# A kernel of routed low-rank layers: 120 columns of z ride along with the router's second product, bias rows come by DMA, x arrives in four pieces

### What is the reference?

```python
base = einsum('btd,od->bto', x, W)
logits = einsum('btd,ed->bte', x, Wr) + one_hot(language) * 5.0
topw, topi = top_k(logits, 2);  gates = sum(one_hot(topi) * softmax(topw))
h = einsum('btd,erd->bter', x, A)
y = base + 2.0 * einsum('bter,bte,eor->bto', h, gates, B)
z = einsum('bsd,od->bso', y, V) + b
u = einsum('bsd,edr->ebsr', y, C)
m = einsum('ebsr,ero,e->bso', u, G, p)
gamma = minimum(0.5 * norm(z) / (norm(m) + 1e-06), 1.0)
out = x + z + gamma * m
```

### Which lines change?

The router's weights and M now stand side by side in one tile, MR: for each block of 128 rows the router's low part, its high part, then M's high part, then M's low part. The router's second matmul (low part of x) takes the high part of the weights and the 120 columns of M behind it, 256 columns in all. z's own product of x's low part with M's high part then takes the other 392 columns. The 120 columns of each tile are copied out of PSUM by ScalarE and added by GpSimd to rows of the bias, which a DMA has written for all 8 tiles into the room of the weights that are no longer needed. x arrives and is split in 4 pieces instead of 2, with M's banks 0 to 3 before the split of half 1. u's high and low part of half 1 are made earlier in the engines' order. `gt` and `u` take the room of `fold`.

```diff
@@ -36,6 +36,8 @@
     HL = 136
     E = HL - ER
     R = ER // E
+    RIDE = 120
     LANG_AT, P_AT = KC * HL, KC * HL + NT
     assert D == O == HALF == 512 and ER == P and FC * P == W
...
@@ -43,6 +45,7 @@
     Q = P // BLK
     HI, LO = 0, 1
+    CHUNKS = (slice(0, KC // 2), slice(KC // 2, KC))
     PRODUCTS = ((HI, HI), (HI, LO), (LO, HI))
...
@@ -88,22 +92,22 @@
-        bias_b = sb("bias_b", [P, O], F32)
         fold = sb("fold", [P, KC, 2, 2 * W], F32R)
-        route = sb("route", [P, KC, 2, HL], F32R)
         x0 = sb("x0", [P, 2, KC, HALF], F32R)
-        M = sb("M", [P, FC, 2, W], F32R)
-        gt = sb("gt", [P, 2, 2, HALF], F32R)
+        MR = sb("MR", [P, FC, 2 * HL + 2 * W], F32R)
+        gt = fold[:, 0].rearrange("p s c -> p (s c)")[:, 0:4 * HALF].rearrange("p (h s c) -> p h s c", h=2, s=2)
+        u = fold[:, 1].rearrange("p s c -> p (s c)")[:, 0:4 * HALF].rearrange("p (h s c) -> p h s c", h=2, s=2)
-        u = sb("u", [P, 2, 2, HALF], F32R)
...
@@ -125,8 +129,12 @@
+        z_ride = sb("z_ride", [P, NT, RIDE], F32)
+        fold_room = fold_f[:].rearrange("p k c -> p (k c)")
+        z_bias = fold_room[:, 0:NT * O].rearrange("p (t o) -> p t o", t=NT)
-        square = fold_f[:, 0:2, 0:O]
+        square = fold_room[:, NT * O:(NT + 2) * O].rearrange("p (i o) -> p i o", i=2)
         norm2 = sb("norm2", [P, NT, 2], F32)
...
@@ -196,6 +206,12 @@
         def by_block(tokens):
             return tokens.rearrange("p (t i c) -> p i t c", t=HT, c=BLK)
+        ROUTE_LO, ROUTE_HI = MR[:, 0:KC, 0:HL], MR[:, 0:KC, HL:2 * HL]
+        def M_part(b, part, cols):
+            at = 2 * HL + part * W
+            return MR[:, b, at + cols.start:at + cols.stop]
         @block.sync
         def _(sp):
             def piece(k, cols):
...
@@ -209,10 +225,13 @@
             for k in range(2, KC):
                 sp.dma_start(fold_f[:, k, :], piece(k, slice(0, 2 * W))).then_inc(fold_in[k], 16)
             sp.dma_start(route_f[:], route_in).then_inc(route_landed, 16)
-            sp.dma_start(x0_f[:], x_0).then_inc(x0_in, 16)
-            sp.dma_start(x1_f[:], x_1).then_inc(x1_in, 16)
+            for i, chunks in enumerate(CHUNKS):
+                sp.dma_start(x0_f[:, chunks], x_0[:, chunks]).then_inc(x0_in[i], 16)
+            for i, chunks in enumerate(CHUNKS):
+                sp.dma_start(x1_f[:, chunks], x_1[:, chunks]).then_inc(x1_in[i], 16)
             sp.dma_start(B_f[:], ffn_B).then_inc(B_in, 16)
-            sp.dma_start(bias_b[:], ffn_b.partition_broadcast(P)).then_inc(bias_in, 16)
+            sp.wait_ge(lo_done, split_no("inA 3"))
+            sp.dma_start(z_bias, ffn_b.partition_broadcast(P).unsqueeze(1).broadcast_to([P, NT, O])).then_inc(bias_in, 16)
             x_rows = x_tok.rearrange("(t p) d -> p t d", p=P)
             for h in range(2):
                 tiles = slice(h * HT, (h + 1) * HT)
...
@@ -240,6 +259,14 @@
         def _(pool):
             pool.iota(experts[:], pattern=[[1, E]], base=0, channel_multiplier=0,
                       allow_small_or_imprecise_dtypes=True).then_inc(experts_done, 1)
+            pool.wait_ge(bias_in, 16)
+            pool.wait_ge(blocks_done, 2)
+            for half in range(2):
+                tiles = slice(half * HT, (half + 1) * HT)
+                pool.wait_ge(z_ride_done, half + 1)
+                pool.tensor_tensor(z_bias[:, tiles, 0:RIDE], z_bias[:, tiles, 0:RIDE], z_ride[:, tiles, :],
+                                   ALU.add).then_inc(z_bias_done, 1)
             for t in range(NT):
                 if t % HT == 0:
                     pool.wait_ge(xt_in[t // HT], 16)
...
@@ -256,8 +283,14 @@
                 act.wait_ge(hl_done, half + 1)
                 if half == 1:
                     act.wait_ge(hl_summed, 1)
-                act.activation(hl_part[:], ps[:, HL_BANK[half]:HL_BANK[half] + HT, HL:2 * HL],
+                act.activation(hl_part[:], ps[:, HL_BANK[half]:HL_BANK[half] + HT, 0:HL],
                                ACT.Copy).then_inc(hl_part_done, 1)
+            def z_ride_out(half):
+                act.wait_ge(hl_summed, half + 1)
+                act.activation(z_ride[:, half * HT:(half + 1) * HT, :],
+                               ps[:, HL_BANK[half]:HL_BANK[half] + HT, 2 * HL:2 * HL + RIDE],
+                               ACT.Copy).then_inc(z_ride_done, 1)
             def exp_margin(half):
                 act.wait_ge(margin_done, half + 1)
...
@@ -301,19 +334,25 @@
                 split_hi(fold[:, k, HI, C_OUT], fold_f[:, k, C_OUT], out_in[k] if k < 2 else fold_in[k])
                 split_hi(fold[:, k, HI, C_IN_A], fold_f[:, k, C_IN_A], inA_in[k] if k < 2 else fold_in[k])
             act.wait_ge(route_landed, 16)
-            act.activation(route[:, :, HI, :], route_f[:, 0:KC * HL].rearrange("p (k c) -> p k c", k=KC),
+            act.activation(ROUTE_HI, route_f[:, 0:KC * HL].rearrange("p (k c) -> p k c", k=KC),
                            ACT.Copy).then_inc(hi_done, 1)
-            split_hi(x0[:, HI], x0_f[:], x0_in)
-            split_hi(x1[:, HI], x1_f[:], x1_in)
-            for bank in range(FOLD_BANKS):
+            split_hi(x0[:, HI, CHUNKS[0]], x0_f[:, CHUNKS[0]], x0_in[0])
+            split_hi(x0[:, HI, CHUNKS[1]], x0_f[:, CHUNKS[1]], x0_in[1])
+            split_hi(x1[:, HI, CHUNKS[0]], x1_f[:, CHUNKS[0]], x1_in[0])
+            for bank in range(HT):
+                M_high(bank)
+            split_hi(x1[:, HI, CHUNKS[1]], x1_f[:, CHUNKS[1]], x1_in[1])
+            for bank in range(HT, FOLD_BANKS):
                 M_high(bank)
             act.wait_ge(B_in, 16)
             act.activation(pB_f[:], B_f[:], ACT.Copy, scale=route_f[:, P_AT:P_AT + 1]).then_inc(pB_done, 1)
             act.wait_ge(pB_done, 1)
             act.activation(pB[:, HI, :], pB_f[:], ACT.Copy).then_inc(hi_done, 1)
             hl_high_low(0)
+            z_ride_out(0)
             exp_margin(0)
             hl_high_low(1)
+            z_ride_out(1)
             exp_margin(1)
             gated_high(0)
             square_z(0)
...
@@ -326,8 +365,8 @@
             square_m(1)
             square_m(2)
             square_z(4)
+            u_high(1)
             square_m(3)
-            u_high(1)
             square_z(5)
             square_m(4)
             square_z(6)
...
@@ -359,7 +398,8 @@
             def hl_sum(half):
                 tiles = slice(half * HT, (half + 1) * HT)
                 dve.wait_ge(hl_part_done, half + 1)
-                dve.tensor_tensor(hl[:, tiles, :], ps[:, HL_BANK[half]:HL_BANK[half] + HT, 0:HL], hl_part[:],
+                dve.tensor_tensor(hl[:, tiles, :], ps[:, HL_BANK[half]:HL_BANK[half] + HT, HL:2 * HL],
+                                  hl_part[:],
                                   ALU.add).then_inc(hl_summed, 1)
             def gate_half(half):
...
@@ -420,12 +460,13 @@
             def add_bias(t):
                 dve.wait_ge(z_done, t + 1)
-                if t == 0:
-                    dve.wait_ge(bias_in, 16)
+                if t % HT == 0:
+                    dve.wait_ge(z_bias_done, 1 + t // HT)
                 if t >= 3:
                     dve.wait_ge(z_squared, t - 2)
                     dve.wait_ge(xz_done, t - 2)
-                dve.tensor_tensor(z_b[:, t % 3, :], ps[:, Z_BANKS[t % 3], :], bias_b[:], ALU.add).then_inc(zb_done, 1)
+                dve.tensor_tensor(z_b[:, t % 3, :], ps[:, Z_BANKS[t % 3], :], z_bias[:, t, :],
+                                  ALU.add).then_inc(zb_done, 1)
             def finish(t):
                 dve.wait_ge(norm_done, t + 1)
...
@@ -443,12 +484,17 @@
             for k in range(KC):
                 for name, cols in ((f"out0_inB {k}", C_OUT0_INB), (f"out {k}", C_OUT), (f"inA {k}", C_IN_A)):
                     split_lo(name, fold[:, k, LO, cols], fold_f[:, k, cols], fold[:, k, HI, cols])
-            split_lo("route", route[:, :, LO, :], route_f[:, 0:KC * HL].rearrange("p (k c) -> p k c", k=KC),
-                     route[:, :, HI, :])
+            split_lo("route", ROUTE_LO, route_f[:, 0:KC * HL].rearrange("p (k c) -> p k c", k=KC),
+                     ROUTE_HI)
             language_bias()
-            split_lo("x0", x0[:, LO], x0_f[:], x0[:, HI])
-            split_lo("x1", x1[:, LO], x1_f[:], x1[:, HI])
-            for bank in range(FOLD_BANKS):
+            split_lo("x0 first", x0[:, LO, CHUNKS[0]], x0_f[:, CHUNKS[0]], x0[:, HI, CHUNKS[0]])
+            split_lo("x0 last", x0[:, LO, CHUNKS[1]], x0_f[:, CHUNKS[1]], x0[:, HI, CHUNKS[1]])
+            for bank in range(HT):
+                M_low(bank)
+            split_lo("x1 first", x1[:, LO, CHUNKS[0]], x1_f[:, CHUNKS[0]], x1[:, HI, CHUNKS[0]])
+            M_low(HT)
+            split_lo("x1 last", x1[:, LO, CHUNKS[1]], x1_f[:, CHUNKS[1]], x1[:, HI, CHUNKS[1]])
+            for bank in range(HT + 1, FOLD_BANKS):
                 M_low(bank)
             split_lo("B", pB[:, LO, :], pB_f[:], pB[:, HI, :])
             hl_sum(0)
...
@@ -468,8 +514,8 @@
             finish(1)
```

(38 more changed lines are left out.)

### What did one profiled run look like?

One profiled execution on the slowest core, in us unless ns is written; L12 is line 12 of the kernel. 1 busy time (PEld: TensorE's weight loads), 2 busy tenths in 40 slices (PEclk: granted clock), 3 DMA queues, 4 the chain that ended last, 5 costly groups with the idle time before them and its releaser, 6 DMA issues.

```text
span 75.7 us, 1051 instructions
## 1 busy us (share of the span) xinstructions
PE 69.2 (91%) x366; PEld 59.0 (78%) x366; DVE 45.0 (59%) x123; ACT 33.1 (44%) x75; POOL 11.1 (15%) x13
## 2 busy tenths in 40 slices
PE   5989999999999999999999999999999999999200
PEld 2359999999989999888888888888888688888000
DVE  0057239917999968998830663154691936339860
ACT  6356239586999031301030266735608151290400
POOL 1000000000000000000000297005106051240630
PEclk9999999999999999999999999999999999999965
DMA  0899999999991000030432200003033040302504
GB/s 11 275 301 347 372 430 435 413 291 344 384 375 58 3 0 0 4 120 34 131 138 66 72 0 0 0 0 138 0 143 138 0 147 0 138 0 77 200 0 139
DMA packets 5669, 10.85 MB, mean 143 GB/s; under 512 B 544, under 2 KB 2336, under 8 KB 5408
## 3 DMA queue, kind: packets, MB, share of 16 engines
q1 hardware_dynamic: 5664, 10.78, 39.6%
HBM read 8.16 MB, written 2.62 MB: 142 GB/s over the span
## 4 chain that ended last, share of the span: by engine, by line
PE 56%; DMA 16%; SPq 6%; issue 6%; DVE 5%; ACT 3%; POOLq 2%; POOL 2%; DVEq 1%
PE ps L557 32%; DMA x_f<-x 16%; PE ps L578 9%; PE ps L547 8%; PE ps L605 5%; DVE x L349 3%; PE ps L550 3%; ACT x L253 3%; POOLq L77 2%; POOL x_out L247 2%; SPq L210 1%; SPq L208 1%; SPq L207 1%; SPq L206 1%; DVE z_b L428 1%
## 5 line engine op out<-in xcount | busy, mean ns | idle before, releaser
L557 PE MATMUL ps<-M,x 128*128 128x512 f32 x96 | 23.0, 390 | 0.0
L557 PEld LDWEIGHTS ps<-M,x 128*128 128x128 f32 x96 | 17.9, 188 | 3.7
L247 POOL TENSOR_TENSOR x_out<-x_out,z_b 128x512 f32<-128x512 f32 x8 | 10.8, 1358 | 60.8 <-DVE z_b L428 60.8
L349 DVE TENSOR_TENSOR fold<-fold_f,fold 128x384 fp32r<-128x384 f32 (+1 forms) x12 | 6.7, 599 | 7.8 <-ACT fold L253 7.8
L497 PE MATMUL ps<-fold 128*128 128x384 f32 x60 | 10.9, 334 | 0.0
L286 ACT ACTIVATE fold_f<-z_b 128x512 f32<-128x512 f32 x7 | 4.4, 631 | 13.7 <-DVE z_b L428 13.6
L497 PEld LDWEIGHTS ps<-fold 128*128 128x128 f32 x60 | 10.3, 188 | 0.0
L505 PE MATMUL ps<-fold 128*128 128x256 f32 x60 | 8.6, 292 | 0.3 <-ACT fold L253 0.3
L505 PEld LDWEIGHTS ps<-fold 128*128 128x128 f32 x60 | 7.8, 192 | 1.2 <-ACT fold L253 0.9
L253 ACT ACTIVATE fold<-fold_f 128x384 fp32r<-128x384 f32 (+1 forms) x12 | 6.2, 554 | 5.5 <-DMA fold_f<-w_fold 5.3
L547 PE MATMUL ps<-route,x 128*128 128x272 f32 x32 | 7.7, 336 | 0.1
(11 more groups left out here) (52 smaller groups left out, 64.3 us busy)
## 6 DMA issues: line engine op xcount, KB each, us to landing
x_f<-x SPq DMA_DIRECT2D x2, 1024.0 KB, 11.2
x_out<-x_tok SPq DMA_DIRECT2D x2, 1024.0 KB, 15.4
out<-x_out SPq DMA_DIRECT2D x7, 256.0 KB, 2.0
fold_f<-w_fold SPq DMA_DIRECT2D x2, 640.0 KB, 7.6
fold_f<-w_fold SPq DMA_DIRECT2D x4, 192.0 KB, 3.4
fold_f<-w_fold SPq DMA_DIRECT2D x2, 256.0 KB, 3.7
blocks_dram<-blocks SPq DMA_DIRECT2D x2, 256.0 KB, 2.1
gt_f<-blocks_dram SPq DMA_DIRECT2D x8, 64.0 KB, 1.9
```

What stands on the lines that cost most here:

```text
L247: pool.tensor_tensor(x_out[:, t, :], x_out[:, t, :], z_b[:, t % 3, :], ALU.add).then_inc(xz_done, 1)
L349: dve.tensor_tensor(lo, raw, hi.bitcast(F32), ALU.subtract).then_inc(lo_done, 1)
L557: return pe.matmul(ps[:, Z_BANKS[t % 3], :], lhs, M[:, k, j, 0:O], start=(k == 0 and (i, j) == PRODUCTS[0]), stop=(k == KC and (i, j) == P ...
```

### How fast was the old version?

| | before |
|---|---|
| time, median of 3 runs | 76.8 us (76.64 to 77.1) |
| profiled execution: time / span | 77.52 us / 75.7 us |
| mean granted TensorE clock | 0.979 of full speed |
| TensorE busy | 69.2 us (91%), 366 matmuls |
| VectorE / ScalarE / GpSimd busy | 45.0 / 33.1 / 11.1 us |
| TensorE busy in 20 to 31 / 31 to 39 / 39 to 45 / 45 to 65 us | 10.86 / 8.00 / 6.00 / 19.96 us |
| bytes moved by DMA | 10.85 MB |

### What was expected?

TensorE was taken to bound the kernel: 76.8 - 1.7 (z's narrower products) - 0.15 (router's earlier start) + 0.15 (wider router products) = 75.1 us, plus 0.1 for new small waits: 75.2 us, range 74.7 to 76.2.

### What happened to the run time?

Run time went up by 1.5%.

The changed kernel is slower: its time is 1.0153 of the kernel before (95% interval 1.0108 to 1.0198), where 75.2 us and a faster kernel were forecast. That is less than 2%, but clear of the noise. Beside a kernel before at 77.1 us this is 77.1 x 1.0153 = 78.3 us. Executions more than 1.5% above the fastest of the same kernel are left out of the comparisons (three of the six of the changed kernel, with 81.6 to 82.92 us, and one of the six before, with 80.87 us), and why the changed kernel had more of them is not shown. The profiled executions of the changed kernel (77.98 us) and of the kernel before (77.52 us) lie closer together than the medians do.

A forecast was written before the change was run, and what follows sets the result against it.

The forecast's parts named there:

- The step that failed: DMA queue before the gated blocks: the 2 MB of bias rows should end before the blocks are written at 32.7 us.
- the strongest way to a slower kernel: Bias rows delay x's rows and gated blocks by 4 us; TensorE waits 2.5 us; 77.6 us; chance of slower 0.06.
- the columns ride nearly free: Router's second product: widening from 136 to 256 columns costs at most 0.005 us each, 32 x 0.005 = 0.15 us.
- the gain on z: z's products: 32 fall from 512 to 392 columns, from 0.228 to 0.174 us each, 1.7 us gained.
- The last tile's gain: End of the kernel: all eight tiles gain, the last included, so the gain reaches the end; the tail stays.
- the router's wait: Router's start at 22.8 us after 0.3 us of idle: banks 0 to 3 ahead of x1 remove it, 0.15 us gained.
- everything else is in time: Copies of ridden columns (about 0.6 us each) and GpSimd's additions (about 1.3 us) fall into idle stretches; gated rows in time.

### Why was the prediction wrong?

**The cause of the slower time.** The change loads the same 2 KB row of bias 1,024 times over, 2 MB, into the tile of bias rows. This transfer keeps all DMA engines busy at 142 GB/s (20 to 28 us), where 357 are moved from 30 to 36 us, mostly x's rows behind it, and it lands only at 31.6 us. The 2 MB of x's rows then occupy the queue until about 36 us, and the gated blocks, which go out to DRAM for their transposition at 31.95 us, need 5.60 us instead of 2.1. TensorE stands still for 1.84 us in the profiled execution, the fastest one measured. When the 2 MB came from 1,024 different rows instead (so that z gets wrong values for its bias), with the same bytes, packets and destination, they moved at 381 GB/s, the wait vanished and the kernel took 0.9851 of the time before; as changed it takes 1.0153. The difference, 3.0% or 2.3 us, is the cost of reading one row again and again. Why such reads are slow is not shown. Issuing x's rows behind the blocks removed the wait as well (0.9906), with the bias transfer as slow as it was. And the bias transfer alone, put into the kernel before, made it slower (1.021).

**The step that failed.** The prediction let the bias rows cost nothing, since their 2 MB "should end before the blocks are written at 32.7 us". Taken by itself this even came true, at 31.6 us; what it left out are the 2 MB of x's rows behind them, which must be through by then too. That asks for 4.2 MB between about 18 us, when x has landed, and 32.7 us, or 285 GB/s, a rate for which no row was given. At the measured 142 GB/s the bias rows alone take 14 to 15 us. The prediction did name this as the strongest way to a slower kernel, with a wait of 2.5 us and 77.6 us, and that is nearly what came; but it gave 0.87 to a faster kernel. By the Trainium skill, "DMA: Bandwidth & Descriptors", section "Queues, rings and completion order", an issuing engine such as SP has one ring on each of the 16 DMA engines, and each DMA engine consumes that ring in order; the 5.60 us behind x's rows, and the 2.2 us once they were taken away from there, agree. With 4.2 MB in one queue ahead of the blocks, half of it at a rate that no row gave, the chance of a faster kernel should have been set far lower.

**Right: the columns ride nearly free.** The prediction gave the widened second router product (256 columns instead of 136) at most 0.005 us more. A pair of router products took 0.236 us before (31 pairs from 23.24 to 30.57 us; the two rounded rows that the prediction added give 0.23) and takes 0.246 in the changed kernel (16 pairs from 22.15 to 26.09 us), somewhat more than allowed: 32 x 0.010 = 0.3 us, instead of 0.15.

**Right in kind, too large in size: the gain on z.** Forecast were 32 x 0.054 = 1.7 us from 32 products of z with 392 instead of 512 columns. With the wait gone (the 2 MB read from 1,024 different rows) the whole change gains 1.49% (1 - 0.9851), or 1.15 us. The chains of waits of that kernel and of the kernel before, from the router's end to the last product of z of the seventh tile, show where it comes from:

- z's own rows sum to 22.88 us instead of 23.93. These are seven tiles, for which 28 x 0.054 = 1.5 us were forecast and 1.05 came. Each product of 512 columns takes 0.232 us from the last instead of 0.227, and this is so in the other kernels of the new layout too (router's weights and M side by side in one tile). There are 64 of z's x products, 24 of its gated ones, 30 of u and 24 of m, 142 in all: 142 x 0.005 = 0.7 us given back. The forecast had assumed that products it did not touch keep their price. A shift by 256 bytes in the kernel before did not raise the distance (0.227 us, ratio 1.0024), while other addresses in the new layout brought u's products, and not z's, back to 0.227. What makes the difference stays open.
- 0.3 us of the gain were not forecast. Before, TensorE waited at 60.6 us for the low part of u of half 1, and three products of m took 0.04 + 0.97 us; with u's parts made earlier they take 0.69. Without this the gain would have been about 0.8 us: that the total is no further off is luck.
- The last tile's gain does not reach the end, against the forecast. From the start of the seventh tile's bias addition to that of the eighth's 4.95 us pass in both kernels (from 65.06 us before, from 64.01 with the other source rows), since VectorE is busy with the end of the seventh tile until then.

**Not to be told from the scatter: the router's wait.** The prediction gained 0.15 us from an earlier start of the router. The idle time in front of it (0.3 us before its first weight load) is gone in the kernels of the new order. But z began at 29.83 us in the changed kernel's profiled execution and at 30.53 in that with other source rows, against 30.41 before, so such executions differ by more than what was to be gained.

**Right but for one execution: everything else is in time.** The prediction let the copies of the ridden columns (0.57 us each) and GpSimd's additions (2.40 us for both, from 37.10 us) fall into idle stretches, and in four of the five profiled kernels that have them TensorE does not wait because of them. The exception is the kernel in which the bias was loaded once for each partition and copied on chip, with its tiles shifted to other addresses. There GpSimd's additions met VectorE's low part of the gated rows, which took 1.76 us instead of 0.69, and TensorE waited 0.84 us. This is one execution, and no comparison here rests on it, but it shows that the two can meet.

### What carries over to other kernels?

Price a broadcast load by its own rate, not by that of ordinary transfers: here one row read 1,024 times came at 142 to 147 GB/s and different rows at 381, so load a row once for each partition and multiply it on chip (256 KB instead of 2 MB, ratio 0.9865), or, untried here, read it from copies in distinct places. Then ask what stands behind a large transfer in its queue: transfers on the critical path (here a transposition through DRAM) must not find the queue full, and bulk loads that are needed late can be issued behind them. When a change moves tiles about, check the distance between matmuls that it did not touch.

### What did the runs show of the hardware?

- The rate of a 2 MB transfer depended on its source addresses by a factor of 2.7 (142 against 381 GB/s) at the same packets, bytes and destination, with the DMA engines shown busy all the time in both.
- While GpSimd copied 3,584 columns in SBUF (20.05 to 23.23 us), VectorE's subtraction of two SBUF operands took 2.82 us instead of 1.22: it ended 1.08 us after the copy, at 24.31 us. Those with one operand in PSUM, which overlap the copy as well, took 2.12 us for four as they did without it. Beside GpSimd's additions in SBUF (38.62 to 41.02 us, one execution) a smaller subtraction of this kind took 1.76 us instead of 0.69. By the Trainium skill, "Advanced Engine Details and Errata", section "GPSIMD Details", GpSimd shares an interface with VectorE and conflicts with its instructions that have two SBUF inputs; these rows agree.
- In the profiled execution (81.48 us) of the kernel before with the bias rows alone, TensorE idled 2.5 us before 43.5 us, and its granted clock then fell to 0.50, that is the level of 1.2 GHz, from 45 to 48 us, before it returned to 1.00. The 12 products behind the wait took 3.36 + 1.25 = 4.61 us; behind the wait of the changed kernel, at a granted clock of 1.00, they took 2.36 + 0.70 = 3.06, so the lower clock cost about 1.5 us. In the changed kernel's profiled execution the wait of 1.84 us was followed by no such fall (its granted clock stayed at 1.00 until 65 us). This is one sighting, and no comparison here rests on it.
